# Fill of a post-norm layer kernel: x taken chunk by chunk for all three output chunks, with other buffers and another load order

**Trace summary.** How to read it: one execution, slowest core, us unless ns; L and a number is a source line. 1 busy time by engine, 2 the same in 40 slices (tenths; PEclk the granted TensorE clock), 3 DMA queues, 4 the chain that set the end, 5 groups by cost and what they waited for, 6 DMA issues and landing times.

```text
span 1513.8 us, 20093 instructions; the slowest of 8 cores (1499.9 to 1513.8 us)
## 1 busy us (share of the span) xinstructions
PE 1460.9 (97%) x7200; PEld 667.8 (44%) x7200; DVE 759.5 (50%) x1289; ACT 277.3 (18%) x735; POOL 143.1 (9%) x255
## 2 busy tenths in 40 slices
PE   5899999999999999999999899999999999999996
PEld 2344444444444444444444444545444444444442
DVE  5777666666666676666153796752111211211144
ACT  2222000000000000000365574422000100100034
POOL 1011111111111111113000000010000000000000
PEclk9999999999999999999999999999999999999998
DMA  8886776777766767777977343882625526427359
GB/s 206 213 214 129 114 115 110 114 115 115 115 114 112 116 115 115 113 115 119 166 128 133 110 164 97 211 174 55 117 38 97 93 50 109 80 46 125 56 153 292
DMA packets 64784, 188.18 MB, mean 124 GB/s; under 512 B 6704, under 2 KB 6832, under 8 KB 64688
## 3 DMA queue, kind: packets, MB, share of 16 engines
q0 software_dynamic: 42416, 130.04, 52.4%
q1 hardware_dynamic: 22272, 56.86, 11.7%
HBM read 300.12 MB, written 16.78 MB: 209 GB/s over the span
## 4 chain that ended last, share of the span: by engine, by line
PE 84%; DMA 10%; DVE 2%; issue 1%; SPq 1%; ACT 1%; POOL 0%; ACTq 0%; DVEq 0%; POOLq 0%
PE psB L313 19%; PE psA L313 18%; PE psB L478 15%; PE psA L478 15%; PE psA L437 6%; DMA xs<-xT 4%; DMA wvb<-wv 3%; PE psA L406 2%; PE psA L417 2%; PE psA L427 2%; PE psB L458 2%; PE psB L284 2%; DMA wraw<-cw 2%; DMA bias_a<-projb 1%; SPq L951 1%
## 5 line engine op out<-in xcount | busy, mean ns | idle before, releaser
L478 PE MATMUL psA<-wfs,x1ta 128*128 128x512 bf16 x1024 | 228.2, 379 | 0.0
L478 PE MATMUL psB<-wfs,x1tb 128*128 128x512 bf16 x1024 | 226.2, 379 | 0.0
L677 DVE TENSOR_TENSOR w<-wraw 128x512 f32<-128x512 bf16 x176 | 121.4, 690 | 188.4 <-DMA wraw<-cw 186.5
L313 PE MATMUL psA<-xt,wraw 128*128 128x512 bf16 x704 | 213.0, 379 | 2.0 <-DVE wab L681 2.0
L313 PE MATMUL psB<-xt,wraw 128*128 128x512 bf16 x704 | 211.3, 379 | 0.0
L313 PE MATMUL psB<-xt,wab 128*128 128x512 bf16 x704 | 209.4, 379 | 0.0
L313 PE MATMUL psA<-xt,wab 128*128 128x512 bf16 x704 | 209.4, 379 | 0.0
L892 POOL DMA_DIRECT2D wraw<-cw x192 | 102.0, 531 | 607.3 <-PE psA L313 260.0
L478 PEld LDWEIGHTS psB<-wfs,x1tb 128*128 128x128 bf16 x1024 | 100.2, 98 | 120.9
L478 PEld LDWEIGHTS psA<-wfs,x1ta 128*128 128x128 bf16 x1024 | 99.6, 98 | 117.2
L680 DVE TENSOR_TENSOR wab<-w,wraw 128x512 bf16<-128x512 f32 x176 | 121.8, 692 | 19.3 <-DVE w L677 1.4
(11 more groups left out here) (105 smaller groups left out, 1091.2 us busy)
## 6 DMA issues: line engine op xcount, KB each, us to landing
wraw<-cw POOLq DMA_DIRECT2D x192, 384.0 KB, 5.7
wfs<-Wp POOLq DMA_DIRECT2D x32, 1024.0 KB, 8.9
xs<-xT SPq DMA_DIRECT2D x32, 513.0 KB, 19.2
xst<-xn SPq DMA_DIRECT2D x16, 1024.0 KB, 5.8
out<-stg SPq DMA_DIRECT2D x32, 512.0 KB, 6.7
pjw<-projw POOLq DMA_DIRECT2D x8, 1024.0 KB, 50.5
wqb<-wq POOLq DMA_DIRECT2D x4, 512.0 KB, 13.5
wkb<-wk POOLq DMA_DIRECT2D x2, 1024.0 KB, 28.0
```

The source lines that it names most:

```text
L313: mm = e.matmul(pbank((oc % 2) * 4 + comp), w, xt_ap(dc, comp), start=(dc == 0), stop=(dc == DC - 1))
L478: mm = e.matmul(pbank(half * 4 + t), x1t_tile(half, dc, t), wfs[n % NWS][:, i * 512:(i + 1) * 512], start=(dc == 0), stop=False)
L677: e.tensor_add(w02[:, :], raw[:, 0:n], raw[:, 2 * n:3 * n]).then_inc(sem["w02_v"], 1)
```

**Starting point.**

| | before |
|---|---|
| time, median of 3 runs (lowest to highest) | 1516.86 us (1515.42 to 1518.76) |
| the profiled execution's own time; its span on the slowest core | 1515.36 us; 1513.8 us (core 6) |
| spans of the 8 cores | 1499.9 to 1513.8 us |
| busy share of the span: TensorE, VectorE, ScalarE, GpSimd | 97%, 50%, 18%, 9% |
| 0 to 140 us on core 6: TensorE busy, DMA share, GB/s | 114.62 us, 0.81, 196 |
| 30.30 to 63.85 us on core 6: TensorE busy, DMA share, GB/s | 28.04 us, 0.86, 210 |
| 63.85 to 95.35 us on core 6: TensorE busy, DMA share, GB/s | 28.04 us, 0.84, 219 |
| 63.85 to 95.35 us on core 0: TensorE busy, DMA share, GB/s | 30.19 us, 0.92, 239 |

**Task.**

```python
def attn(x):
    y = conv1d(x, conv_w, taps=3, padding="SAME") + conv_b   # 4096 -> 3 * 1024
    q, k, v = split(y, 3)
    qh, kh, vh = q @ wq + bq, k @ wk + bk, v @ wv + bv
    p = softmax(where(causal, (qh / 8) @ kh.T, -1e9))
    o = (p @ vh) @ wo + bo
    return o @ proj_w + proj_b                               # 1024 -> 4096

def ffn(x):
    return x @ W.T + b + sum_e probs[e] * (x @ A[e].T) @ B[e].T

x = layernorm(x + attn(x))
x = layernorm(x + ffn(x))
```

**Modification.** The fill takes x chunk by chunk: for each chunk TensorE does the 6 matmuls of oc 1, the 6 of oc 2 and the 4 of oc 0 before it goes to the next. The places for weights become six in the fill, two for each of the three output chunks, so that a piece's load waits for the same output chunk's piece two groups earlier; from the 25th piece on the four old places are used in turn. To make room the bf16 copies of x go from eight to five, each freed when its plain matmuls are done (`dc_t`) instead of when its group is. VectorE transforms a group's first x chunk, then the weights, then the other three. SyncE loads two chunks of x, waits for the first piece of weights, and goes on; the eight small constants are loaded after x chunk 24 instead of after chunk 6.

```diff
-NXP = 8
+NXP = 5
...
+FILL = 24
+SLOT = [(2 + g % 2, 4 + g % 2, g % 2)[(1, 2, 0).index(oc)] if p < FILL
+        else p % NSLOT for p, (oc, g) in enumerate(PIECES)]
+USE = [SLOT[:p].count(SLOT[p]) for p in range(NPC)]
+LAST_USER = [max([q for q in range(p) if SLOT[q] == SLOT[p]], default=-1)
+             for p in range(NPC)]
...
-        def plain_piece(p, oc, g):
-            raw, b0 = wraw[p % NSLOT], 4 + 2 * (oc - 1)
-            e.wait_ge(wraw_ld[p % NSLOT], 16 * (p // NSLOT + 1))
-            for c in range(NP):
-                dc = g * NP + c
+        def fill_chunk(dc):
+            g, c = dc // NP, dc % NP
+            for oc in PLAIN:
+                p = 3 * g + oc - 1
+                if c == 0:
+                    e.wait_ge(wraw_ld[SLOT[p]], 16 * (USE[p] + 1))
                 if oc == PLAIN[0]:
                     e.wait_ge(sem["xp_a"], dc + 1)
+                raw = wraw[SLOT[p]]
                 for tap in range(3):
                     for h in range(2):
                         mm = e.matmul(
-                            pbank(b0 + h),
+                            pbank(4 + 2 * (oc - 1) + h),
                             raw[:, (tap * NP + c) * 128:
                                 (tap * NP + c + 1) * 128],
                             xp[dc % NXP][:, h * TH + tap:h * TH + tap + TH],
                             start=(dc == 0 and tap == 0),
                             stop=(dc == DC - 1 and tap == 2))
-            mm.then_inc(sem["piece_t"], 1)
+                if c == NP - 1:
+                    mm.then_inc(sem["piece_t"], 1)
+            p = 3 * g + 2
+            raw, ab = wraw[SLOT[p]], wab[SLOT[p]]
+            if c == 0:
+                e.wait_ge(sem["wab_v"], W_COUNT[p])
+            e.wait_ge(sem["xt_v"], 3 * (dc + 1))
+            for comp in range(4):
+                if comp == 0:
+                    w = raw[:, c * 128:(c + 1) * 128]
+                elif comp == 3:
+                    w = raw[:, (2 * NP + c) * 128:(2 * NP + c + 1) * 128]
+                else:
+                    w = ab[:, ((comp - 1) * NP + c) * 128:
+                           ((comp - 1) * NP + c + 1) * 128]
+                mm = e.matmul(pbank(comp), w, xt_ap(dc, comp),
+                              start=(dc == 0), stop=(dc == DC - 1))
+                if comp == 0:
+                    mm.then_inc(sem["dc_t"], 1)
+            if c == NP - 1:
+                mm.then_inc(sem["piece_t"], 1)
 
         def min_piece(p, oc, g):
-            raw, ab = wraw[p % NSLOT], wab[p % NSLOT]
+            raw, ab = wraw[SLOT[p]], wab[SLOT[p]]
             e.wait_ge(sem["wab_v"], W_COUNT[p])
-            if oc == 0:
-                e.wait_ge(sem["xt_v"], 3 * NP * (g + 1))
-            elif g == 0:
+            if g == 0:
                 if oc == 3:
                     e.wait_ge(sem["cd_a"], 4)
                 else:
@@ -315,11 +344,10 @@
                                   start=(dc == 0), stop=(dc == DC - 1))
             mm.then_inc(sem["piece_t"], 1)
 
-        for p, (oc, g) in enumerate(PIECES):
-            if oc in PLAIN:
-                plain_piece(p, oc, g)
-            else:
-                min_piece(p, oc, g)
+        for dc in range(DC):
+            fill_chunk(dc)
+        for p in range(FILL, NPC):
+            min_piece(p, PIECES[p][0], PIECES[p][1])
 
...
             if dc >= NXP:
-                e.wait_ge(sem["piece_t"], 3 * ((dc - NXP) // NP) + 2)
+                e.wait_ge(sem["dc_t"], dc - NXP + 1)
...
             if oc == 0:
-                for dc in range(g * NP, (g + 1) * NP):
+                x_transform(g * NP)
+            w_transform(p)
+            if oc == 0:
+                for dc in range(g * NP + 1, (g + 1) * NP):
                     x_transform(dc)
-            w_transform(p)
...
         for p, (oc, g) in enumerate(PIECES):
-            if p >= NSLOT:
-                e.wait_ge(sem["piece_t"], p - NSLOT + 1)
-            e.dma_start(out=wraw[p % NSLOT][:, :], in_=cw[oc, g, :, :]
-                        ).then_inc(wraw_ld[p % NSLOT], 16)
+            if LAST_USER[p] >= 0:
+                e.wait_ge(sem["piece_t"], LAST_USER[p] + 1)
+            e.dma_start(out=wraw[SLOT[p]][:, :], in_=cw[oc, g, :, :]
+                        ).then_inc(wraw_ld[SLOT[p]], 16)
...
         for dc in range(DC):
+            if dc == 2:
+                e.wait_ge(wraw_ld[SLOT[0]], 16)
             if dc >= NXS:
                 e.wait_ge(sem["xt_v"], 3 * (dc - NXS + 1))
                 e.wait_ge(sem["xp_a"], dc - NXS + 1)
             e.dma_start(out=xs[dc % NXS][:, :],
                         in_=xT[dc * 128:(dc + 1) * 128, :]
                         ).then_inc(xs_ld[dc % NXS], 16)
-            if dc == NXS:
+            if dc == 24:
```

More of the change, by code:

```diff
@@ L50 @@
 XT = 53760
+XP_END = REG1 + 6144 + NXS * 4128 + NXP * 2080
 RING = 184832
@@ L166, in build_nc @@
             for i in range(NSLOT)]
+    wraw += [sb(f"wraw{NSLOT + i}", XP_END + i * 3072,
+                (128, 3 * NP * 128), BF16) for i in range(2)]
     wab = [sb(f"wab{i}", RING + i * 5120 + 3072, (128, 2 * NP * 128), BF16)
@@ L228, in build_nc @@
         "bm0_ld", "bm1_ld",
-        "prep_v", "xt_v", "xp_a", "cd_a", "w02_v", "wab_v", "piece_t", "u2_a", "ysum_v",
+        "prep_v", "xt_v", "xp_a", "cd_a", "dc_t", "w02_v", "wab_v", "piece_t", "u2_a", "ysum_v",
         "conv_v", "qk_t", "qk_a", "vt_t", "vt_v", "wo_t", "wo_a", "pj_t",
@@ L235, in build_nc @@
     xs_ld = [nc.alloc_semaphore(f"xs{i}_ld") for i in range(NXS)]
-    wraw_ld = [nc.alloc_semaphore(f"wraw{i}_ld") for i in range(NSLOT)]
+    wraw_ld = [nc.alloc_semaphore(f"wraw{i}_ld") for i in range(NSLOT + 2)]
     wq_ld = [nc.alloc_semaphore(f"wq{i}_ld") for i in range(4)]
```

**Effect.** Change in run time: +1.1%.

The changed kernel took 1532.92 us (median of 4 runs) and the kernel before 1517.31 us in the same comparison: a ratio of 1.0106, 95% interval 1.0088 to 1.0125. It is slower by about 16 us, where 6 us of gain were forecast. All times and ratios here are of executions in which neither die ran at a lower granted clock than the other.

What follows compares the result with a forecast made beforehand. It took the fill to be bound by the last x arrival plus one chunk's work: 10.4 us saved, less 0.8 and 2.6 us at the handover and 1 us for a slower first group, gives 6 us, to 1511 us (1504.5 to 1516.5).

Steps and rivals of the forecast that it cites:

- the handover: From fill to 26th piece: 0.8 us waiting for plain-bank copies and 2.6 us more for the 26th piece's weights given back.
- only one chunk's work follows the last arrival: End of the fill: after the last x arrival only one chunk's matmuls, about 3.5 us, remain, ending at 130.9 us.
- the forecast end of 129.4 us: End of the fill: 130.9 us brought forward by about 1.5 us, 10.4 us earlier than before.
- two weight groups in flight bring the arrivals forward: In the fill: with an earlier first piece, this brings arrivals forward by about 1.5 us, a guess.
- an earlier first piece brings them forward too: Start of the fill: together with two weight groups in flight, arrivals come about 1.5 us earlier, a guess.
- The way to the other side: In the fill: bursts of three weight pieces land slowly, VectorE holds x back, groups take 17.5 us; 1520 us; slower 0.08.
- TensorE is almost never idle behind the fill, so that time saved reaches the end whole: Behind the fill: TensorE almost never waits, so time saved in the fill, 10.4 us before deductions, should shorten the whole.

**Why the prediction was wrong.**

The measured 1.06% loss has three causes, each a load that came too late and a stretch at the lower TensorE clock behind the wait. In the mean of the cores the fill became 4.6 us longer, the handover behind it (to the end of the 26th piece) 6.4 us, and the rest, in which the projection lies, 5.5 us. Each stage came back to within 0.8 us of the kernel before, or below it, when its load alone was mended, and with all three mended the kernel took 0.9996 times the time of the one before.

- **The step that failed first: "only one chunk's work follows the last arrival", the last x chunk.** The forecast took the last copy of x, at 126.36 us, and added one chunk's matmuls, for an end of the fill near 130.9 us. In the changed kernel the last copy began at 128.76 us on the slowest core and the fill ended near 145.6 us, 17 us behind it. x was not what ended the fill: TensorE had fallen behind earlier, on weights, and then worked off a backlog. Even with a third place for oc 0's weights the last copy began at 124.95 us and the fill ended near 137.3 us on the slowest core. The other bound was the larger one: TensorE's start plus its waits plus its matmuls, which took 113 us on the cores that waited least. By it the forecast end of 129.4 us left some 2.4 us for all waits behind a start at 14.0 us; the kernel before had 11.3 us of them on its slowest core. With all three loads mended the fill's end came 0.8 us earlier in the mean, where the forecast had 10.4 us.
- **That two weight groups in flight bring the arrivals forward.** They did the opposite. All three pieces of a group now end within 2.2 us, so their places come free together and three loads go out in one batch, beside the x chunks in the other queue. On the slowest core the third took 14.4 to 19.6 us where TensorE came to wait for it, and the matmuls of the group that was to hide it 13.9 us. So from the third group on they took 18.7, 13.9, 22.7, 13.9 and 15.0 us. Behind the two longest waits, 3.18 and 5.54 us, TensorE ran part of a chunk at the lower clock, which cost 1.5 and 2.5 us more; the waits of the whole fill summed to only 1.5 us more than on the slowest core before. In the mean of the cores it was 3.8 us more of waiting and 2.8 us more in the matmuls, less 2.1 us by an earlier start. The Trainium skill's page "DMA: Bandwidth & Descriptors" (Queues, rings and completion order) says that a DMA engine takes turns between the queues that have work for it; the trace agrees, as the third load of a batch took 7.4 us once the x chunks were done. With oc 0's weights loaded a group earlier the latest core's fill ended at 139.1 us instead of 146.6 us.
- **That an earlier first piece brings them forward too.** On the slowest core the first weights landed in 12.38 us and TensorE began at 14.19 us, against 14.03 us before. Other cores began at 11.0 to 13.9 us, and the mean start came 2.1 us earlier. But the first group ended at 30.6 to 33.9 us, and the next one began 1.6 us later in the mean than before, since the other weights and the held-back third x chunk came no sooner.
- **The way to the other side was named and held too unlikely.** Batches that land late and stretch the groups were the forecast's strongest counter-case, at 1520 us, and slower had a chance of 0.08. It had VectorE hold back x; what TensorE waited for was oc 0's transformed weights themselves. The prices for it were in the rows of the kernel before: a middle landing time of 10.6 us and a worst of 22.9 us with loads spread out, for a batch of three that had under 14 us.
- **The handover was seen and mis-sized.** The forecast had 0.8 us for the copies out of the plain banks (the PSUM banks of oc 1 and 2) and 2.6 us for the weights of the 26th piece, 3.4 us in all. Measured on the slowest core were 0.64 us and 3.40 us of waiting, and then some 2.7 us more because TensorE ran the next 5.4 us at a granted clock of 0.50 (1.2 GHz), after an idle time of 3.40 us. The Trainium skill's page "TensorE: Matmul & The Clock Gate" (Part 1) says that the slow clock is the default and that activity lifts it; the trace agrees. The forecast priced waits by their length alone. With another order of the weight places, which frees the 26th piece's place a group earlier, the stage fell from 13.3 to 7.7 us.
- **That TensorE is almost never idle behind the fill, so that time saved reaches the end whole, was wrong about the rest.** In the projection a 2048 KB load for the feed-forward stage now went out 1.13 us ahead of a load of xn instead of 0.81 us behind it, on every core. The load of xn then landed in 15.2 to 17.0 us instead of 5.6 to 7.5 us, its bias with it, and TensorE stood still for 4.8 to 6.6 us. With that one load a projection tile later the load of xn landed in 5.7 to 7.7 us and the kernel fell from 1.0106 to 1.006 times the time of the one before. Why the change moved that issue by 1.94 us is open: it goes out 0.55 us behind the tile that it waits for instead of 2.50 us, and two instructions more or fewer in GpSimd's program did not move it.

**What to carry to other kernels.**

When the order of matmuls changes, ask when buffers come free as well as when data are wanted: pieces that end together release their places together, and the last load of such a batch is the one to price, at the landing time of a full queue. A bound from the last arrival holds only if the engine is not already behind; set the engine's start plus its work plus its waits beside it. A wait can cost more than its length: here 3.2 to 5.9 us of idle time cost 1.5 to 2.7 us more at the lower clock. A stage without slack between two queues can turn on which of two loads is issued first, so a change far upstream may cost there.

**What the runs showed of the hardware.**

- A change that leaves GpSimd's order of work behind the fill as it was moved one issue of its by 1.94 us, the same on all cores within 0.02 us: 0.81 to 0.82 us behind the neighbouring load in both kernels with the old fill, 1.13 to 1.14 us ahead of it in all kernels with the new fill and the same wait. The cause wasn't found.
- Which of two loads goes out first by about 1 us, in two queues, decided when the smaller one lands: 1024 KB landed in 15.2 to 17.0 us on the 8 cores with a 2048 KB load issued 1.13 us ahead of it, in 5.6 to 7.5 us with that load 0.81 us behind it, and in 5.7 to 7.7 us with it 1.03 us behind. The 2048 KB took 15.6 to 17.7, 16.7 to 21.1 and 17.0 to 20.1 us.
- A wait of 3.40 us cost TensorE some 2.7 us more: 13 matmuls in the next 5.4 us, where the full clock would have done some 25. After the late wait of 5.92 us it was the same: the 8 matmuls of the next projection tile took 3.41 us of the chain instead of 1.73 us. In the fill, chunks behind waits of 3.18 and 5.54 us took 4.94 and 5.94 us instead of 3.46 us, at a granted clock of 0.69 and 0.57.
